# Four fused graph layers: the order of work at the end of layer 2, and where the column sums are taken

## The chip, the cores and the metric

The kernel runs on one core of one Trainium2 chip, as one launch. The metric is the device time of that launch in microseconds. An execution with the profiler on gives the trace; TensorE (PE), VectorE (DVE), ScalarE (ACT), GpSimd (POOL) and SyncE (SP) are the core's engines. Each works through its own list of instructions strictly in order and waits for semaphores where the program says so.

## The reference, cut to what matters

`x` is 3327 x 256, `adj` a 0/1 matrix of 3327 x 3327, both float32. Four layers follow each other, each with a residual and a layer norm (mean and variance over the 256 features, eps 1e-5):

```
x = layernorm(x + adj @ (x @ W) + b)                        # layer 1 (8 heads, as one product)
x = layernorm(x + L1(x, adj))                               # layer 2
x = layernorm(x + (adj != 0) @ (x @ W + b) / deg[:, None])  # layer 3, deg = column sums of adj
x = layernorm(x + norm(adj + I) @ ((x @ W1.T + b1) @ W2.T + b2))    # layer 4
```

and L1 of layer 2 is

```
attn_a = sigmoid([adj @ x, x] @ Wa.T + ba);  attn_b = sigmoid([adj @ x, x] @ Wb.T + bb)
h = x @ W_sa;  scores = (h @ a_left)[:, None] + (h @ a_right)[None, :]
e = where(adj != 0, exp(-leaky_relu(scores, 0.01)), 0);  attn = e / (sum(e, axis=1) + 1e-5)
sigmoid(attn_a * (attn @ h) + attn_b * (adj @ (x @ W_gcnb) + b_gcnb))
```

## The kernel before

The code counts layers from 0: its `layer1` is layer 2 above, and its `layer2`, which begins at the place of interest, is layer 3. Rows are padded to 26 blocks of 128 (NB = 26). Transposed adjacency stays on chip in 8 bit (`adj_t`). `x` is held in float32 (`x32`) and, for the big products, as a pair of float16 tiles, high part and remainder (`xs`; `xs2` is a second buffer for the first 14 blocks of the next layer). The high part is ScalarE's (`x_high`, L437), the remainder VectorE's (`x_low`, L1036); one call converts two blocks, and a layer has Q = 13 of them.

Layer 2 goes over the target nodes in seven chunks of columns (c = 0 to 6), six of 512 and a last one of 256, each with 13 steps (q) of two source blocks. In a step TensorE does `plain_step` (adj @ x, 8 matmuls, L800, three steps ahead) and `weighted_step` (12 matmuls with the attention weights, L817). The weights of a step are made on the way: exponentials on ScalarE (L450), a mask on VectorE (L1200), the high part on ScalarE (`high`, L509), the remainder on VectorE (`low`, L1210), in a ring of four buffers (WRS = 4): `high` of step g waits until weighted step g-4 is done. So ScalarE and VectorE run up to three steps ahead.

What has been summed for a chunk is copied off PSUM by ScalarE (`take_z` L545, `take_ut` L552) and finished during the next chunk, in units of two blocks, 13 in all (0 to 12). Unit u goes through:

- TensorE, `attention_products(u)` (L785, L787), which writes all of `quad` and so waits until unit u-1 is mixed, and until both copies of its chunk are there
- VectorE, `gate_dots` (L1219), then `unit_columns` (L1228 to L1239), which reads the products
- ScalarE, `tanh_gates` (L525)
- VectorE, `unit_coefs` (L1245, L1249)
- ScalarE, `weigh_plain` (L531)
- VectorE, `unit_mix` (L1257), whose semaphore is `mixed`
- ScalarE, `tanh_blocks` (L538)
- VectorE, `unit_residual` (L1265) with the norm's statistics (L1049, L1052)
- GpSimd, the inverse deviation, four small operations (L372 to L383)
- VectorE, `shift_rows` (L1079), whose semaphore `x_done` lets ScalarE convert the two blocks.

`unit_parts(n)` on ScalarE and VectorE is a table written by hand that says which of these stands at which step n = 13c + q; n from 91 (STEPS) on are the parts left over behind the last chunk. Units 10 and 11 belong to chunk 5 and unit 12 to chunk 6. The products of units 10 and 11 stand behind weighted steps 2 and 9 of chunk 6, those of unit 12 behind step 0 of the next layer's first chunk.

ScalarE also takes the column sums of `adj_t` for the next layer (`degrees(k)`, L518, k = 0 to 51): each reads half a block row, 1664 elements, and its accumulator gives the sum. SyncE waits for all 52 before it loads a bias into the same scratch buffer (L325). Nothing else but VectorE's reduction before the next layer's first products needs them.

Of the kernel before, what the change touches and what calls it, by code (L numbers as in the profile page):

```python
# [23 lines left out]
def four_graph_layers(nc, x, adj, w0, b0, w_sa, a_sa, w_gcn, b_gcn, wa, ba, wb, bb, w2, b2,  # L24
# [7 lines left out]
    NB = (N + P - 1) // P  # L32
# [3 lines left out]
    Q = NB // 2  # L36
    PAIRS = (Q - 1) // 2
    WIDE, NARROW = 512, 256
    CH = NP // WIDE + 1
    HALVES = NP // NARROW  # L40
# [3 lines left out]
    XS = 2.0 ** 11  # L44
# [8 lines left out]
    STEPS = Q * CH  # L53
# [14 lines left out]
    with ctx:  # L68
        def sb(name, shape, dt):
            return ctx.enter_context(nc.sbuf_tensor(name, shape, dt))  # L70
# [7 lines left out]
        xs = sb("xs", [P, NB, 2, D], F16)  # L78
# [108 lines left out]
        def wait(eng, s, value):  # L187

            if isinstance(value, int) and value <= 0:
                return  # L190
            eng.wait_ge(s, value)
# [56 lines left out]
        def widths(c):  # L248

            return WIDE if c < CH - 1 else NARROW  # L250
# [168 lines left out]
        def _(act):  # L419
# [91 lines left out]
            def degrees(k):  # L511

                m, part = divmod(k, 2)
                if k == 0:
                    act.wait_ge(cols_pool, 6)
                    act.wait_ge(adj_kept, Q * HALVES)
                wait(act, deg_part, k)
                a.activation(spill[:, :], adj_t[:, m, part * (NP // 2):(part + 1) * (NP // 2)],  # L518
                             ACT.Copy, accum_out=degp[:, part * NB + m:part * NB + m + 1]).then_inc(deg_part, 1)

            def tanh_gates(unit):

                two = slice(unit % 2 * 2, unit % 2 * 2 + 2)
                act.wait_ge(gate_pre, unit + 1)
                a.activation(gate[:, two, :], gate[:, two, :], ACT.Tanh, scale=0.5).then_inc(gate_tanh, 1)  # L525
# [14 lines left out]
            def take_z(c):  # L540

                width = widths(c)
                act.wait_ge(z_done, Q * (c + 1))
                act.wait_ge(prod_done, NB + 4 * c)
                a.activation(zt[:, :, 0:width], PZ[:, :, 0:width], ACT.Copy).then_inc(zt_ready, 1)  # L545

            def take_ut(c):

                width = widths(c)
                act.wait_ge(step_done, Q * (SW1 + c + 1))  # L550
                act.wait_ge(prod_done, NB + 4 * c)
                a.activation(ut[:, :, 0:width], PA[:, :, 0:width], ACT.Copy).then_inc(ut_ready, 1)  # L552
# [14 lines left out]
            def unit_parts(n):  # L567

                c, q = divmod(n, Q)
                if c > 0:  # L570
                    first_unit, second_unit = 2 * (c - 1), 2 * (c - 1) + 1
                    if q == 9:
                        tanh_gates(first_unit)
                    if q == 11:
                        weigh_plain(first_unit)
                if c > 1:
                    first_unit, second_unit = 2 * (c - 2), 2 * (c - 2) + 1
                    if q == 0:
                        tanh_blocks(first_unit)
                    if q == 3:  # L580
                        tanh_gates(second_unit)
                    if q == 5:
                        weigh_plain(second_unit)
                    if q == 7:
                        tanh_blocks(second_unit)

            def layer1():
                take_zt(pairs[0], SW1, NB - 4, WIDE)
                for n in range(0, STEPS):
                    c, q = divmod(n, Q)  # L590
                    high(n)
                    if n + 2 < STEPS:
                        exponentials(n + 2)
                    if c == 0:
                        if q == 0:
                            middle_blocks()
                        if q == 1:
                            cap(GROUPS[1], GROUPS[2])
                        if q == 8:
                            last_blocks()  # L600
                    if c > 0 and q == (2 if c == 1 else 1):
                        take_z(c - 1)
                    if c > 0 and q == 3:
                        take_ut(c - 1)
                    unit_parts(n)
                    if c == CH - 2 and q % 2 == 0:
                        act.wait_ge(x_done, NB + q + 2)
                        x_high(xs2, q // 2, XS)
                    k = 8 * c + q - 4
                    if 4 <= q < 12 and c > 0 and k - 8 < 2 * NB:  # L610
                        degrees(k - 8)
            layer1()
            take_z(CH - 1)
            take_ut(CH - 1)

# [6 lines left out]
            def layer2(c, cp, width):  # L623
                if first(c):
                    later(EARLY, Q - 3, 2 * NB - 6)
                    for k in range(8 * (CH - 1), 2 * NB):
                        degrees(k)
                    for n in range(STEPS, STEPS + 6):
                        unit_parts(n)
                    later(Q - 3, Q - 2, 2 * NB - 4)  # L630
                    unit_parts(STEPS + 7)
                    tanh_gates(HALVES - 1)
                    weigh_plain(HALVES - 1)
                    later(Q - 2, Q - 1, 2 * NB - 2)
                    tanh_blocks(HALVES - 1)
                    later(Q - 1, Q, 2 * NB)
                    return
                else:
                    take_zt(pairs[cp], SW2 + c, 2 * NB + 4 * (c - 1), WIDE)
                    if c > 1:  # L640
                        take_turned(2 * c - 3)
                    if c < CH - 1:
                        take_turned(2 * c - 2)
# [310 lines left out]
        def _(dve):  # L954
# [77 lines left out]
            def x_low(dest, q, base, scale):  # L1032

                two = bass.ds(2 * q, 2)
                dve.wait_ge(hi_done, base + q + 1)
                v.scalar_tensor_tensor(out=dest[:, two, 1, :], in0=x32[:, two, :], scalar=scale, in1=dest[:, two, 0, :],  # L1036
                                       op0=ALU.mult, op1=ALU.subtract).then_inc(xs_ready, 1)
# [175 lines left out]
            def gate_dots(unit):  # L1213

                for b in range(2):
                    blk = 2 * unit + b
                    for side in range(2):
                        wait(dve, xab_dots, 2 * blk + side - 1)
                        v.scalar_tensor_tensor(out=t[:, side, :], in0=x32[:, blk, :], scalar=1.0,  # L1219
                                               in1=vrow[:, side, :], op0=ALU.mult, op1=ALU.mult,  # L1220
                                               accum_out=xab[:, blk % 4, side:side + 1]).then_inc(xab_dots, 1)
# [47 lines left out]
            def unit_parts(n):  # L1269

                c, q = divmod(n, Q)
                if 0 < c < CH:
                    first_unit, second_unit = 2 * (c - 1), 2 * (c - 1) + 1
                    if q == 4:
                        gate_dots(first_unit)
                    if q == 7:
                        unit_columns(first_unit)
                    if q == 9:
                        unit_coefs(first_unit)
                    if q == 10:  # L1280
                        gate_dots(second_unit)
                    if q == 11:
                        unit_mix(first_unit)
                if c > 1:
                    first_unit, second_unit = 2 * (c - 2), 2 * (c - 2) + 1
                    if q == 0:
                        unit_residual(first_unit)
                    if q == 1:
                        unit_columns(second_unit)
                    if q == 2:  # L1290
                        shift_rows(2 * first_unit, HALVES + first_unit, 0)
                    if q == 3:
                        unit_coefs(second_unit)
                    if q == 5:
                        unit_mix(second_unit)
                    if q == 7:
                        unit_residual(second_unit)
                    if q == 9:
                        shift_rows(2 * second_unit, HALVES + second_unit, 1)
# [12 lines left out]
                    x_low(xs2, n % Q // 2, 2 * Q, XS)  # L1312

            for q in range(EARLY, Q - 3):
                x_low(xs, q, 2 * Q, XS)
            for n in range(STEPS, STEPS + 5):
                unit_parts(n)
            gate_dots(HALVES - 1)
            unit_parts(STEPS + 5)  # L1320
            unit_columns(HALVES - 1)
            x_low(xs, Q - 3, 2 * Q, XS)
            unit_parts(STEPS + 7)
            unit_coefs(HALVES - 1)
            unit_parts(STEPS + 9)
# [137 lines left out]
```

## Time and profile before

| | us |
|---|---|
| median of 3 runs (lowest, highest) | 987.66 (987.61, 988.39) |
| profiled execution | 986.38 |
| its span, first to last instruction | 984.6 |
| TensorE matmuls busy | 907.0 (92% of the span) |
| VectorE busy | 619.8 (63%) |
| ScalarE busy | 435.3 (44%) |
| GpSimd busy | 83.1 (8%) |
| 52 column sums (L518), ScalarE | 81.9 |

Busy shares are means over the whole span. The slices of the page and the waits of a stretch say where an engine that is busy on the mean stands still, and a row of the timeline shows in brackets for how long its engine was idle before it and whose work ended that. Where a row starts before the one above it has ended, the two are pipelined; the distance between starts is then what an instruction takes.

### The profile page before, as it was taken

How to read it: one execution, taken by the hardware profiler on the slowest of the kernel's cores; microseconds unless marked ns; L12 is line 12 of the kernel's file. 1: busy time of each engine (PE TensorE's matmuls, PEld its weight loads, DVE VectorE, ACT ScalarE, POOL GpSimd, SP SyncE). 2: the span in 40 equal slices, each digit the busy share in tenths (PEclk: the TensorE clock that was granted, in tenths of full speed). 3: DMA queues.
4: the chain of work that ended last, by engine and by line, in shares of the span. 5: the costliest groups of instructions: out<-in, count | busy, mean ns of one | idle time of the engine just before them, and what ended most of it. 6: DMA issues, size and time to landing. Idle time of an engine off the chain costs nothing. (4 is left out here: it accounts for less than half of the span.)

```text
span 984.6 us, 12997 instructions
## 1 busy us (share of the span) xinstructions
PE 907.0 (92%) x4964; PEld 506.3 (51%) x4964; DVE 619.8 (63%) x1494; ACT 435.3 (44%) x583; POOL 83.1 (8%) x184
## 2 busy tenths in 40 slices
PE   0659999999999999999999999996699999999995
PEld 0445555655454445554555455575345555585553
DVE  4777687777799567577675877663532343343556
ACT  3545242521466677686876868677200000010000
POOL 0000011001410000010100101000100000000112
PEclk9989999999999999999999999999799999999998
DMA  7885546440001001010010000000000000000012
GB/s 285 271 305 225 232 154 263 180 109 12 1 17 22 1 1 11 1 12 1 1 11 1 1 6 1 1 1 1 3 1 1 1 1 1 1 1 1 22 44 75
DMA packets 20776, 56.07 MB, mean 57 GB/s; under 512 B 7661, under 2 KB 16491, under 8 KB 17387
## 3 DMA queue, kind: packets, MB, share of 16 engines
q1 hardware_dynamic: 20714, 55.24, 16.8%
q8 instruction: 39, 0.64, 0.3%
q14 instruction: 23, 0.19, 0.1%
HBM read 51.81 MB, written 3.42 MB: 56 GB/s over the span
## 5 line engine op out<-in xcount | busy, mean ns | idle before, releaser
L695 PE MATMUL sum<-adj_t,xs 128*128 128x512 fp8e4 (+1 forms) x1064 | 245.1, 367 | 0.0
L817 PE MATMUL sum<-zone,xs 128*128 128x512 f16 (+1 forms) x1092 | 232.0, 364 | 1.7 <-DVE zone L1210 1.7
L1210 DVE TENSOR_TENSOR zone<-zone 128x1024 f16<-128x1024 f32 (+1 forms) x91 | 104.3, 1147 | 102.7 <-ACT zone L509 102.5
L817 PEld LDWEIGHTS sum<-zone,xs 128*128 128x128 f16 x1092 | 106.7, 98 | 114.2 <-issue 2.1
L800 PE MATMUL sum<-adj_t,xs 128*128 128x512 fp8e4 (+1 forms) x728 | 158.9, 364 | 0.0
L1042 DVE CAST adj_t<-quad 128x512 fp8e4<-128x512 bf16 x169 | 111.0, 684 | 48.2 <-PE quad L684 47.4
L695 PEld LDWEIGHTS sum<-adj_t,xs 128*128 128x128 f16 x1064 | 98.8, 99 | 77.0
L509 ACT ACTIVATE zone<-zone 128x1024 f16<-128x1024 f32 (+1 forms) x91 | 90.1, 990 | 107.2 <-PE sum L817 96.4
L1200 DVE SCALAR_TENSOR_TENSOR zone<-zone,columns,adj_t 128x512 f32<-128x512 f32 (+1 forms) x182 | 120.7, 705 | 0.2
L450 ACT ACTIVATE zone<-slb,columns 128x512 f32<-128x512 f32 (+1 forms) x182 | 114.5, 677 | 0.7
L684 PE MATMUL quad<-idb,zone 128*128 128x128 bf16 x676 | 69.7, 230 | 46.4 <-ACT zone L426 36.8
L800 PEld LDWEIGHTS sum<-adj_t,xs 128*128 128x128 f16 x728 | 71.1, 98 | 74.3
L426 ACT ACTIVATE zone<-zone 128x3328 bf16<-128x3328 f32 x26 | 77.1, 2969 | 55.8 <-PE quad L684 35.1
L684 PEld LDWEIGHTS quad<-idb,zone 128*128 128x128 bf16 x676 | 51.3, 102 | 86.0 <-issue 27.1
L372 POOL TENSOR_TENSOR little<-little 128x2 f32<-128x2 f32 x52 | 17.8, 342 | 811.8 <-DVE little L1052 797.4
L695 PE MATMUL sum<-adj_t,zone 128*128 128x512 fp8e4 (+1 forms) x392 | 82.5, 364 | 0.0
L518 ACT ACTIVATE spill<-adj_t 128x1664 bf16<-128x1664 fp8e4 x52 | 81.9, 1574 | 0.1
L941 PE MATMUL sum<-adj_t,zone 128*128 128x512 fp8e4 (+1 forms) x364 | 75.8, 364 | 0.0
L648 ACT ACTIVATE slb<-quad 128x512 f32<-128x512 f32 x13 | 7.8, 597 | 133.9 <-PE quad L873 133.9
L433 ACT ACTIVATE zt<-sum 128x1024 f32<-128x1024 f32 (+1 forms) x14 | 13.5, 962 | 116.5 <-PE sum L695 116.5
L695 PEld LDWEIGHTS sum<-adj_t,zone 128*128 128x128 f16 x392 | 38.3, 98 | 38.1
L941 PEld LDWEIGHTS sum<-adj_t,zone 128*128 128x128 f16 x364 | 35.6, 98 | 36.2
(144 smaller groups left out, 740.1 us busy)
## 6 DMA issues: line engine op xcount, KB each, us to landing
zone<-in_adj_dram SPq DMA_DIRECT2D x25, 1663.5 KB, 8.5
out_dram<-x SPq DMA_DIRECT2D x6, 512.0 KB, 2.9
x<-in_x_dram SPq DMA_DIRECT2D x2, 1024.0 KB, 7.9
slb<-sl_rows SPq DMA_DIRECT2D x6, 256.0 KB, 4.2
zone<-in_adj_dram SPq DMA_DIRECT2D x1, 1455.6 KB, 10.0
x<-in_x_dram SPq DMA_DIRECT2D x1, 1152.0 KB, 8.2
sl_rows<-columns SPq DMA_DIRECT2D x26, 0.5 KB, 6.4
bias<-in_L_gnn_b_dram SPq DMA_DIRECT2D x3, 128.0 KB, 3.9
```

The costliest lines, as they stand in the source:

```text
L426: a.activation(rawb[:, 2 * hp + s, :], raw[:, s, :], ACT.Copy, accum_out=rowsum[:, bass.ds(2 * h + s, 1)]).then_inc(cast_done, 1)
L450: ins = a.activation(wf[:, g % WFS, mi, 0:width], slb[:, c % 2, 0:width], ACT.Exp, scale=-0.99, bias=wbias[:, 2 * q + mi:2 * q + mi + 1])
L509: a.activation(wr[:, g % WRS, 0, :, 0:width], wf[:, g % WFS, :, 0:width], ACT.Copy).then_inc(w_high, 1)
L518: a.activation(spill[:, :], adj_t[:, m, part * (NP // 2):(part + 1) * (NP // 2)], ACT.Copy, accum_out=degp[:, part * NB + m:part * NB + m ...
L684: ins = nc.tensor.transpose(turned[:, bank, mi * NARROW + j * P:mi * NARROW + (j + 1) * P], blockm, idb[:, :])
L695: ins = mm(bank[:, f, 0:width], parts[:, 2 * q + mi, part, f * P:(f + 1) * P], adj_t[:, 2 * q + mi, start:start + width], start=(is_first ...
L800: ins = mm(PZ[:, f, 0:width], xs[:, 2 * q + mi, part, f * P:(f + 1) * P], adj_t[:, 2 * q + mi, c * WIDE:c * WIDE + width], start=(q == 0 a ...
L817: ins = mm(PA[:, f, 0:width], xs[:, 2 * q + mi, part, f * P:(f + 1) * P], wr[:, g % WRS, wpart, mi, 0:width], start=(q == 0 and mi == 0 an ...
L941: ins = mm(pairs[u % 2][:, at // WIDE, 0:w], us[:, 2 * q + mi, part, :], adj_t[:, 2 * q + mi, start + at:start + at + w], start=(first(q) ...
L1042: v.tensor_copy(adj_t[:, bass.ds(2 * q, 2), bass.ds(h * NARROW, NARROW)], turned[:, (hp + qp) % 2, 0:WIDE].rearrange("p (m n) -> p m n", m ...
L1200: ins = v.scalar_tensor_tensor(out=wf[:, g % WFS, mi, 0:width], in0=wf[:, g % WFS, mi, 0:width], scalar=wcap[:, 2 * q + mi:2 * q + mi + 1] ...
L1210: v.tensor_tensor(wr[:, g % WRS, 1, :, 0:width], wf[:, g % WFS, :, 0:width], wr[:, g % WRS, 0, :, 0:width], ALU.subtract).then_inc(w_low, 1)
```

## The change

Two things on ScalarE and one on VectorE; no operation is added or removed.

- The 52 column sums are spread otherwise: before, eight in each of chunks 1 to 6 (steps 4 to 11) and four behind the last chunk; after, seven in chunk 0 (steps 6 to 12), nine in each of chunks 1 to 5 (steps 4 to 12), none later.
- On ScalarE, behind the last step: `tanh_blocks(10)`, then `take_z`, `tanh_gates(11)`, `weigh_plain(11)`, then `take_ut`; the x conversions 7 to 9 and on follow. Before: both copies, conversions 7 to 9, four column sums, and then these parts.
- On VectorE, behind the last step: `unit_columns(11)`, `unit_residual(10)`, `shift_rows(10)`, `unit_coefs(11)`, `gate_dots(12)`, `unit_mix(11)`, then `x_low` 7 to 10, `unit_columns(12)` and on as before. Before: `x_low` 7 to 9 first, then unit 10's residual, unit 11's columns and so on, and `x_low` 10 behind `unit_columns(12)`.

```diff
@@ -606,11 +606,15 @@
                     if c == CH - 2 and q % 2 == 0:
                         act.wait_ge(x_done, NB + q + 2)
                         x_high(xs2, q // 2, XS)
-                    k = 8 * c + q - 4
-                    if 4 <= q < 12 and c > 0 and k - 8 < 2 * NB:
-                        degrees(k - 8)
+                    if c == 0 and q >= 6:
+                        degrees(q - 6)
+                    if 0 < c < CH - 1 and q >= 4:
+                        degrees(7 + 9 * (c - 1) + q - 4)
             layer1()
+            unit_parts(STEPS)
             take_z(CH - 1)
+            unit_parts(STEPS + 3)
+            unit_parts(STEPS + 5)
             take_ut(CH - 1)
@@ -623,10 +627,6 @@
             def layer2(c, cp, width):
                 if first(c):
                     later(EARLY, Q - 3, 2 * NB - 6)
-                    for k in range(8 * (CH - 1), 2 * NB):
-                        degrees(k)
-                    for n in range(STEPS, STEPS + 6):
-                        unit_parts(n)
                     later(Q - 3, Q - 2, 2 * NB - 4)
                     unit_parts(STEPS + 7)
                     tanh_gates(HALVES - 1)
@@ -1312,14 +1312,16 @@
                     x_low(xs2, n % Q // 2, 2 * Q, XS)
+            unit_parts(STEPS + 1)
+            unit_parts(STEPS)
+            unit_parts(STEPS + 2)
+            unit_parts(STEPS + 3)
+            gate_dots(HALVES - 1)
+            unit_parts(STEPS + 5)
             for q in range(EARLY, Q - 3):
                 x_low(xs, q, 2 * Q, XS)
-            for n in range(STEPS, STEPS + 5):
-                unit_parts(n)
-            gate_dots(HALVES - 1)
-            unit_parts(STEPS + 5)
+            x_low(xs, Q - 3, 2 * Q, XS)
             unit_columns(HALVES - 1)
-            x_low(xs, Q - 3, 2 * Q, XS)
             unit_parts(STEPS + 7)
             unit_coefs(HALVES - 1)
             unit_parts(STEPS + 9)
```

## Rows read from the trace of the kernel before

**Rows 1.** The page's second part: TensorE's busy tenths in 40 slices of 24.6 us.

```profile
PE   0659999999999999999999999996699999999995
```

**Rows 2.** Waits, 600 to 720 us: who for whom, total us, times, longest.

```profile
PE quad L785 <- DVE zone L1257: 17.5, 3, 14.3
```

**Rows 3.** Timeline of TensorE: start us, us, line, operation, count, [idle before, releaser].

```profile
652.32 1.11 PE L785 MATMUL quad<-wg,zt 128*128 128x258 f32 x4 [1.57 <-DVE zone L1257]
...
672.88 1.11 PE L785 MATMUL quad<-wg,zt 128*128 128x258 f32 x4 [1.55 <-DVE zone L1257]
...
675.57 1.03 PE L787 MATMUL quad<-wsa,ut 128*128 128x257 f32 x4
...
681.24 1.89 PE L695 MATMUL sum<-adj_t,zone 128*128 128x512 fp8e4 x8
697.47 2.06 PE L785 MATMUL quad<-wg,zt 128*128 128x258 f32 x4 [14.35 <-DVE zone L1257]
...
702.94 10.52 PE L695 MATMUL sum<-adj_t,zone 128*128 128x512 fp8e4 x48
...
717.62 7.07 PE L695 MATMUL sum<-adj_t,xs 128*128 128x512 fp8e4 x32
```

**Rows 4.** Windows: stretch, length, busy us of PE, PEld, DVE, ACT, POOL; PEclk; DMA.

```profile
670.00:680.00 10.00, 8.45 (x62) 7.19 (x60) 3.40 (x10) 4.71 (x9) 0.00 (x0) 1.00 0.01 2
...
698.00:700.00 2.00, 2.00 (x6) 1.58 (x5) 0.00 (x0) 0.00 (x0) 0.00 (x0) 0.50 0.00 0
```

**Rows 5.** Timeline of VectorE, 651 to 715 us.

```profile
651.30 0.88 DVE L1257 SCALAR_TENSOR_TENSOR zone<-quad,little,zone 128x256 f32<-128x256 f32 x2 [0.57 <-ACT zone L531]
...
690.64 0.76 DVE L1265 SCALAR_TENSOR_TENSOR x<-zone,x 128x256 f32<-128x256 f32 x2 [6.16 <-ACT zone L538]
...
692.05 0.41 DVE L1052 BATCH_NORM_AGGREGATE little<-little 128x2 f32<-128x6 f32 x2
...
694.09 0.73 DVE L1079 TENSOR_SCALAR x<-x,little 128x256 f32<-128x256 f32 x2 [0.55 <-POOL little L383]
694.74 0.16 DVE L1245 TENSOR_SCALAR little<-little 128x4 f32<-128x4 f32 x1
...
695.07 0.42 DVE L1219 SCALAR_TENSOR_TENSOR t<-x,vrow 128x256 f32<-128x256 f32 x1
...
696.45 0.88 DVE L1257 SCALAR_TENSOR_TENSOR zone<-quad,little,zone 128x256 f32<-128x256 f32 x2
...
703.22 0.16 DVE L1232 SCALAR_TENSOR_TENSOR little<-quad,little 128x4 f32<-128x4 f32 x1 [5.82 <-PE quad L787]
...
704.10 0.67 DVE L1036 SCALAR_TENSOR_TENSOR xs<-x,xs 128x512 f16<-128x512 f32 x1
...
714.92 0.69 DVE L1036 SCALAR_TENSOR_TENSOR xs<-x,xs 128x512 f16<-128x512 f32 x1 [0.70 <-ACT xs L437]
```

**Rows 6.** Timeline of ScalarE, 647 to 696 us.

```profile
647.81 1.57 ACT L518 ACTIVATE spill<-adj_t 128x1664 bf16<-128x1664 fp8e4 x1
...
681.44 0.60 ACT L552 ACTIVATE ut<-sum 128x512 f32<-128x512 f32 x1 [3.33 <-PE sum L817]
...
695.19 0.91 ACT L531 ACTIVATE zone<-zone,little 128x256 f32<-128x256 f32 x2 [2.21 <-DVE little L1249]
```

**Rows 7.** Timeline of ScalarE at the edge between chunks 1 and 2.

```profile
377.20 1.06 ACT L509 ACTIVATE zone<-zone 128x1024 f16<-128x1024 f32 x1 [1.81 <-PE sum L817]
```

**Rows 8.** Timeline of VectorE and TensorE in chunk 0: step 12's weights, their use.

```profile
310.92 1.23 DVE L1210 TENSOR_TENSOR zone<-zone 128x1024 f16<-128x1024 f32 x1 [0.17 <-ACT zone L509]
...
324.25 2.75 PE L817 MATMUL sum<-zone,xs 128*128 128x512 f16 x12
```

**Rows 9.** Waits of VectorE, 658.9 to 672.8 us.

```profile
DVE zone L1210 <- ACT zone L509: 4.6, 3, 3.6
```

**Rows 10.** Timeline of GpSimd, 662 to 665 us: the trip for unit 9.

```profile
662.47 0.35 POOL L372 TENSOR_TENSOR little<-little 128x2 f32<-128x2 f32 x1 [27.55 <-DVE little L1052]
...
664.29 0.32 POOL L383 TENSOR_TENSOR little<-columns,little 128x2 f32<-128x2 f32 x1
```

## The prediction

> **What bounds the kernel now.** I read the page's forty slices first: behind the start TensorE stands at nine tenths or more in every slice but two of 6, between 664 and 714 us, and nearly the last [rows 1]. So a change elsewhere is worth only what it does to TensorE, and the place to look is the end of the second layer. The view of waits between 600 and 720 us names one thing: TensorE stood 17.5 us in three places before the attention products (L785), each time for VectorE's mix (L1257), once for 14.3 us [rows 2]. The timeline of TensorE gives the places: units 10, 11 and 12, whose products start at 652.32, 672.88 and 697.47 us after 1.57, 1.55 and 14.35 us of rest [rows 3]. Those 1.9 us belong to the long rest too.
>
> Why 14.35 us: unit 12's products need the mix of unit 11. VectorE did that mix at 696.45, behind the residual of unit 10 at 690.64, for which it stood 6.16 us waiting for ScalarE's tanh (L538) [rows 5]. ScalarE had first to copy the last sums (681.44, released by TensorE's last weighted product) [rows 6], then three x conversions and the four column sums left over, at 1.57 us each. VectorE itself sat on the x conversions (x_low), which need ScalarE's, before it came to unit 10.
>
> **The change, part by part**, in the time of the profiled execution: span 984.6, run 986.38; the median of the three runs shown is 987.66, so 1.3 above it, and I take the gain off the median.
>
> *Column sums.* Work stays 52 sums. Chunk 0 gets 7 (from step 6), chunks 1 to 5 nine each instead of eight, the narrow chunk 6 none instead of eight, the end none instead of four. The twelve added in wide chunks I cost at nothing. In chunks 1 to 5 the ninth sits after step 12's exponentials, where ScalarE then rests 1.81 us for TensorE before its next conversion [rows 7]; the sum is 1.57 [rows 6]. (The edges of chunks 2 to 4 have the same 1.81, that of chunk 5 has 1.92.) ScalarE also runs three steps ahead of TensorE there, by the ring of four weight buffers, so a shortfall of a few tenths would be made up. In chunk 0, step 12 has its weights at 310.92+1.23 = 312.15 and TensorE uses them at 324.25 [rows 8]: margin 12.1. In front of that conversion stand six new sums, 9.4 us (10.6 at 1.76 with the accumulator read), even if none hid in ScalarE's rests. Without cover, all twelve would cost 12 x 1.57 = 18.8: that end is a rival below.
>
> *Chunk 6 without sums.* TensorE's rest before unit 10 followed a sum on ScalarE at 647.81 [rows 6], but VectorE had only 0.57 of idle before its mix at 651.30 [rows 5]: gain 0.57 at most. I take 0.6 (the sum's whole 1.57 is the other end, no gain the lower). Then VectorE is the chain up to unit 11's rest; from 659 to the mix of unit 10 it waited for ScalarE's conversions 4.6 us in three pieces, the first, 3.6, is TensorE's own pace, so 1.0 goes, and 0.2 for a tanh (a read of the same view, not shown) [rows 9]. The rest there was 1.55: gain 1.0 to 1.55, taken 1.2. Products of unit 11 start 1.8 earlier, at 671.1, with 0.3 of rest left.
>
> *The end.* New order on VectorE: columns 11, residual 10, shift 10, coefficients 11, gate dots 12, mix 11, and only then the x conversions. On ScalarE: tanh 10, copy z, tanh gates 11, weigh 11, copy u. Step by step in the old clock of time (shift all by -1.8 at the end):
> - unit 11's products end at 675.57+1.03 = 676.60 [rows 3]; VectorE reads them 0.12 later, as 703.10 to 703.22, and the columns take 0.88 (703.22 to 704.10) [rows 5]: 677.60. In the old order the columns lay beside GpSimd's trip; now they are ahead of it, the price of this order is those 0.88.
> - residual 10 to mix 11: 690.64 to 696.45 = 5.81 [rows 5]: residual and statistics 1.41 up to the aggregate (692.05), 2.04 through GpSimd to the shift at 694.09, 0.65 shift, 0.33 coefficients (694.74 to 695.07), 1.38 dots. Tanh 10 is long done, since nothing but the conversion of step 12 is ahead of it. The mix starts at 683.41.
> - mix 0.88, and 0.14 to TensorE (697.33 to 697.47): 684.43.
> - ScalarE's weighing hangs on the coefficients: 695.19 against a residual at 690.64, plus 0.91 [rows 6]: 683.06, then copy u, 0.60 [rows 6]: 683.66. This is a wait added: copy u, which TensorE needs for unit 12, and the x conversions behind it, now queue behind the weighing. It lands 0.6 before the mix ends, so costs nothing.
> - TensorE itself would be there at 681.24+1.7 = 683.0 [rows 3]: 1.4 of rest remains instead of 14.35.
>
> Unit 12 thus starts at 684.43 instead of 697.47: 13.0. With a rest that short I take the clock to stay at 2.4 GHz, as it did at 670 to 680 [rows 4]: 1.9 more.
>
> GpSimd's trip is bounded from both sides. From its first operation to the end of its last it took 2.14 us at 662.47, with VectorE's masks beside it [rows 10], and 1.5 in the trip inside the 2.04 above. After the change VectorE waits during the trip, so I take the short one; the other end is +0.6. The Trainium skill (GPSIMD Engine Reference, Specifications) says that GpSimd shares its SBUF interfaces with VectorE and contends with VectorE instructions of two SBUF inputs. By it the trip is the short one here, and the two rows agree in direction; with the long one the time would be 0.6 higher.
>
> *What is late next.* The x conversions 7 to 10 move behind the mix, done by some 687 (four of 0.6 on each engine), while TensorE has six steps on earlier data, 10.4 us, before it needs step 7. The last conversion, step 12's, ended at 715.6 and TensorE came to it at 717.62 + 3 x 1.73 = 722.8 [rows 3, 5]: 7.2 of margin. The chain from unit 12's products to it is the same as before, with one conversion less, so the margin stays. SyncE's load of b31, which waits for the last sum, moves from 690 to some 628 and lands in a buffer nobody uses then. From there to the end everything shifts with TensorE.
>
> Sum: 0.6 + 1.2 + 13.0 + 1.9 = 16.7; 987.66 - 16.7 = **970.9**, span about 967.9.
>
> **Rivals.**
> *The clock still falls* in the 1.4 us of rest. For it: the engine has been in 256-column pieces and rests twice before; against it: two rests of 1.57 and 1.55 left 1.00 [rows 4]. It gives back 1.9: 972.8. The Trainium skill (TensorE: Matmul & The Clock Gate, HAM oscillation) says that idle gaps between matmuls make the gate put the engine back to half its clock. By that rule the old 14.35 costs the clock, and the trace agrees (0.50); taken for the rest that remains, it would make the time 972.8.
> *The end's chain is longer than I add it*: the long GpSimd trip, a semaphore step or two more, and no gain before unit 10 or 11, because VectorE has the same amount to do there. Price up to 0.6 + 1.8: 973.3.
> *No rest remains* (the old order's tenths vanish): another 1.4 off, 969.5.
> *The sums bind ScalarE in the wide chunks* (the other side). Place: steps 4 to 12 of each chunk, where ScalarE does a conversion 0.96, exponentials 1.23 and a sum 1.57, 3.8 of the 4.3 that a step takes TensorE (all in the same timeline), with tanh and weighing on top. If it ran out of its three steps of lead, every added sum would stand before TensorE: 18.8 - 16.7 = 2.1 slower, 989.8. It decides from a lead of zero; the rest of 1.81 after each chunk's step 12 [rows 7] and the unbroken nines [rows 1] say that the lead is regained in every chunk.
>
> **How the numbers follow.** Forecast 78 in 100, clock 6, longer chain 8, no rest 5, sums binding 3. The range 969.0 to 973.6 takes in the first four (0.5 beyond the one with no rest, and 0.3 beyond the longest chain). A measurement can tell 0.2%, 2 us, from no change: every case but the last is over 14 us faster, so faster 0.96, same 0.01, slower 0.03.
>
> **What would show it.** TensorE's waits at L785 fall from 17.5 to about 2.7 us (1.0, 0.3, 1.4); unit 12's products take 3.6 us at a clock of 1.00; VectorE's order after its last weight tile is columns, residual, shift, mix, with one wait for GpSimd of about 1.6; TensorE has no new rest before 640 us; ScalarE no sum after 630. Wrong would be: a rest before any weighted product in chunks 1 to 5, a rest of TensorE at step 7 to 12 of the next layer, or copy u ending after the mix.

## The result, and the profile after

The changed kernel takes 970.25 us (median of 4 runs, 968.87 to 971.71) against 987.63 (986.70 to 988.39): ratio 0.9825, 95% interval 0.9808 to 0.9842. The forecast was 970.9, with a range of 969.0 to 973.6. The profiled execution took 970.26 with a span of 968.5.

The forty slices of the changed kernel: the two slices of 6 are gone [rows 1].

```profile
PE   0649999999999999999999999999999999999995
```

The waits between 600 and 720 us (who for whom, total, times, longest). TensorE's 17.5 us in three places [rows 2] have become 2.1 in two. ScalarE now waits longest for TensorE's weighted products (19.4 us) and VectorE for ScalarE's conversions (17.4); these are engines with time to spare, and the 2.1 us are all that TensorE stands still there.

```profile
PE quad L785 <- DVE zone L1257: 2.1, 2, 1.2
```

TensorE's timeline at the same places as in [rows 3]: the first products of units 10, 11 and 12, and the next layer behind them.

```profile
652.90 1.11 PE L785 MATMUL quad<-wg,zt 128*128 128x258 f32 x4 [0.87 <-DVE zone L1257]
...
671.81 1.11 PE L785 MATMUL quad<-wg,zt 128*128 128x258 f32 x4
...
683.27 1.11 PE L785 MATMUL quad<-wg,zt 128*128 128x258 f32 x4 [1.21 <-DVE zone L1257]
...
686.83 10.52 PE L695 MATMUL sum<-adj_t,zone 128*128 128x512 fp8e4 x48
```

The window in which unit 12's products run: the clock column (the one behind POOL) is at 1.00, against 0.50 in [rows 4]; it is 1.00 too from 682 to 684, where the rest lies.

```profile
684.00:686.00 2.00, 2.00 (x11) 1.74 (x10) 1.60 (x4) 1.07 (x3) 0.00 (x0) 1.00 0.00 0
```

And VectorE's timeline, the new chain from unit 11's products to its mix, to be read against [rows 5]. The residual at 676.53 no longer waits for the tanh; up to the mix at 682.25 VectorE is idle in two places only, for the products and for GpSimd.

```profile
675.65 0.16 DVE L1232 SCALAR_TENSOR_TENSOR little<-quad,little 128x4 f32<-128x4 f32 x1 [3.31 <-PE quad L787]
...
676.53 0.74 DVE L1265 SCALAR_TENSOR_TENSOR x<-zone,x 128x256 f32<-128x256 f32 x2
...
679.89 0.73 DVE L1079 TENSOR_SCALAR x<-x,little 128x256 f32<-128x256 f32 x2 [1.63 <-POOL little L383]
...
682.25 0.87 DVE L1257 SCALAR_TENSOR_TENSOR zone<-quad,little,zone 128x256 f32<-128x256 f32 x2
```

**A common zero.** The spans of the two profiles differ by 16.1 us and the medians by 17.4. The difference arises ahead of anything changed: this is the first product of layer 2 in the two timelines of TensorE, before and after.

```profile
265.43 1.89 PE L800 MATMUL sum<-adj_t,xs 128*128 128x512 fp8e4 x8
```

```profile
266.71 1.89 PE L800 MATMUL sum<-adj_t,xs 128*128 128x512 fp8e4 x8
```

The changed kernel's profiled run came there 1.28 us later; by 98 us, while the adjacency is still being loaded, the lateness is there (the same quad transposes at 96.99 and 98.27). Over the twelve kernels of this study the start of layer 2 lies anywhere from 265.4 to 267.8. So below each profile is also compared by its **rest of the span**, the span less the start of layer 2 (the time behind that start, not idle time): 984.6 - 265.4 = 719.2 before, 968.5 - 266.7 = 701.8 after, 17.4 less, which is what the medians say.

### The profile page after: what moved, and what is told of

Its sections match the earlier page's. It is cut to its first block and busy times, and to the rows that moved or that the text cites. A ratio compares the mean times of both kernels' runs of the same rounds, so it can differ in the third digit from the quotient of the medians.

```text
span 968.5 us, 12997 instructions
## 1 busy us (share of the span) xinstructions
PE 906.0 (94%) x4964; PEld 505.9 (52%) x4964; DVE 618.7 (64%) x1494; ACT 435.2 (45%) x583; POOL 83.1 (9%) x184
## 5 line engine op out<-in xcount | busy, mean ns | idle before, releaser
L433 ACT ACTIVATE zt<-sum 128x1024 f32<-128x1024 f32 (+1 forms) x14 | 13.5, 962 | 118.1 <-PE sum L695 118.1
```

## The experiments

| kernel | median us (range, n) | ratio to before (95%) | rest of the span | TensorE's rests before units 10, 11, 12 |
|---|---|---|---|---|
| before | 987.63 (986.70-988.39, 4) | 1 | 719.2 | 1.57, 1.55, 14.35 |
| after | 970.25 (968.87-971.71, 4) | 0.9825 (0.9808-0.9842) | 701.8 | 0.87, none, 1.21 |
| order at the end alone | 972.72 (971.99-973.59, 4) | 0.9842 (0.9828-0.9857) | 704.2 | 1.57, 1.55, 1.22 |
| sums alone | 978.81 (978.37-979.30, 4) | 0.9904 (0.9889-0.9918) | 710.3 | 0.87, none, 8.10 |
| VectorE's order alone | 987.28 (986.51-989.35, 10) | 0.9989 (0.9980-0.9999) | 719.2 | 1.58, 1.56, 14.29 |
| tanh 10 first alone | 983.79 (982.59-986.17, 7) | 0.9958 (0.9947-0.9970) | 715.7 | 1.57, 1.55, 10.04 |
| before, rest filled | 985.76 (984.92-986.88, 8) | 0.9976 (0.9966-0.9986) | 717.2 | 1.57, 1.55, 0.97 |
| after, mix 11 first | 969.48 (967.77-970.20, 5) | 0.9810 (0.9792-0.9827) | 700.3 | 0.87, none, none |
| the same, and mix 9 earlier | 967.31 (966.62-969.06, 4) | 0.9795 (0.9777-0.9812) | 699.7 | 0.20, none, none |
| after, 52 sums more | 1000.18 (1000.10-1000.27, 2) | 1.0125 (1.0102-1.0148) | 731.0 | see text |
| after, 20 more, steps 4-7 | 974.98 (974.52-975.23, 4) | 0.9866 (0.9849-0.9882) | 706.2 | 0.87, none, 1.22; four more in text |
| after, 20 more, steps 9-12 | 971.03 (970.56-971.87, 4) | 0.9828 (0.9811-0.9845) | 703.3 | 0.86, none, 1.21 |

Each ratio is against runs of the kernel before made beside it. A rest of TensorE delays what follows by some 0.15 us more than its number, since matmuls that follow each other without one overlap by that much; on VectorE it is some 0.08.

### Which half of the change pays

**The order at the end alone.** Against the kernel after:

```diff
-                    if c == 0 and q >= 6:
-                        degrees(q - 6)
-                    if 0 < c < CH - 1 and q >= 4:
-                        degrees(7 + 9 * (c - 1) + q - 4)
+                    k = 8 * c + q - 4
+                    if 4 <= q < 12 and c > 0 and k - 8 < 2 * NB:
+                        degrees(k - 8)
...
                     later(EARLY, Q - 3, 2 * NB - 6)
+                    for k in range(8 * (CH - 1), 2 * NB):
+                        degrees(k)
```

> Only the order at the end is changed; the column sums stay where they were in chunks 1 to 6, and the last four stand on ScalarE behind the x conversions 7 to 9. My theory: the order at the end is worth what the step 'the end' said, 13.0 us of rest and 1.9 us of clock; the rests before units 10 and 11 stay at 1.57 and 1.55, the one before unit 12 is 1.2 to 1.5, and the time is some 972.5 (14.5 to 15.5 below before). The four sums now delay the conversions 10 to 12, which have 7 us of margin, so cost nothing. Rival, the moved sums are what counted: then the rest before unit 12 stays above 6 us and the time is above 978.

Measured 972.72. The three waits of TensorE add up to 4.3 us, and the last is that of the changed kernel to a hundredth: the order alone removes 13.1 of the 14.35 us and the slow products with them. The four sums stood on ScalarE at 686.2 to 692.9, between conversions 9 and 10, and made nobody late: from unit 12's products to the end the two kernels take the same 285.2 to 285.3 us. The rival, that the sums were what counted, falls.

**The sums alone.** Against the kernel before, only `degrees` is moved as in the change.

> Only the column sums are moved into chunks 0 to 5; the order at the end is that of before. My theory: ScalarE's tanh of unit 10 comes four sums (6.7 us) earlier, but still behind both copies and three conversions, and VectorE's residual behind its three conversions: rest before unit 12 about 8 us, of unit 10 0.9, of unit 11 none, the clock falls at the end of the rest and costs 1 to 2 us. Time some 979 (8 to 9 below before). Rival, the sums were the whole queue: rest under 3 us and a time near 972. Rival, the sums bind ScalarE in the wide chunks: new rests of TensorE between 330 and 640 us.

Measured 978.81, as expected. TensorE's timeline:

```profile
690.44 2.06 PE L784 MATMUL quad<-wg,zt 128*128 128x258 f32 x4 [8.10 <-DVE zone L1256]
...
695.67 8.58 PE L694 MATMUL sum<-adj_t,zone 128*128 128x512 fp8e4 x39
```

The rest is 8.10 us and the products still take 5.2 us. There was no new rest of TensorE between the start of layer 2 and 650 us, so the twelve sums added to wide chunks cost nothing. The two halves alone give 15.0 and 8.9 us by the rest of the span (719.2 - 704.2, 719.2 - 710.3), together 17.4: they overlap, because both take away the same wait of unit 12, and only the 2.4 us before units 10 and 11 are the sums' own.

**VectorE's order alone.** Against before, the second hunk on VectorE of the change and nothing else.

> Only VectorE's order at the end is changed; ScalarE's order and sums are those of before. My theory: VectorE was waiting for ScalarE's tanh of unit 10 at 690, whatever stood in front of it, so nothing moves: rest before unit 12 14.3 us, time 987.6 within 0.2%. Rival, VectorE's conversions in front of unit 10 were the block: the rest falls by several us and the time to below 984.

Measured 987.28, and its rest of the span is that of before to a tenth (719.2): nothing moved, as expected. VectorE ended unit 11's columns some sixteen microseconds earlier and then stood at the residual (its timeline, in which all is 2.4 us later for the late start):

```profile
679.90 0.15 DVE L1239 RECIPROCAL little<-little 128x2 f32<-128x2 f32 x1
693.02 0.76 DVE L1265 SCALAR_TENSOR_TENSOR x<-zone,x 128x256 f32<-128x256 f32 x2 [12.96 <-ACT zone L538]
```

So with ScalarE's order as it was, VectorE's conversions ahead of unit 10 were no block; the next run shows them as one once the tanh is out of the way.

**The tanh of unit 10 first, alone.**

```diff
             layer1()
+            unit_parts(STEPS)
             take_z(CH - 1)
             take_ut(CH - 1)
...
-                    for n in range(STEPS, STEPS + 6):
+                    for n in range(STEPS + 1, STEPS + 6):
                         unit_parts(n)
```

> The kernel before with one edit: ScalarE's tanh of unit 10 stands ahead of the copies of the last sums; the sums, the rest of ScalarE's order and all of VectorE's stay. My theory, of a queue in which each link is late by itself: VectorE then stands at its own three conversions until 684.5 in the old clock of time and does unit 10's residual there instead of at 690.6; but unit 11's tanh gates still stand behind the four column sums (690.2), so the coefficients come at 690.5, the mix ends at 693.1 and unit 12's products start at 693.2 instead of 697.5: 4.3 us less rest, some 983.4. Rival, the tanh of unit 10 was the one block: the rest falls by 6 us or more (the residual's 6.2), to 981.5 or less. Rival, the order inside the queue does not matter as long as the sums are in it: nothing moves.

Measured 983.79, and a rest of 10.04 us, 4.3 less. The products behind it took 6.27 us, against 5.47 before, so that only 3.5 of the 4.3 show in the rest of the span; the expectation had left the price of the clock as it was. VectorE's timeline shows the two links that then bind, one behind the other: its own conversions, held by ScalarE's, with unit 10's residual right behind them at 686.47, and then ScalarE's tanh gates behind the four sums.

```profile
684.65 1.90 DVE L1037 SCALAR_TENSOR_TENSOR xs<-x,xs 128x512 f16<-128x512 f32 x3 [7.75 <-ACT xs L437]
...
692.50 0.17 DVE L1246 TENSOR_SCALAR little<-little 128x4 f32<-128x4 f32 x1 [1.84 <-ACT little L525]
```

With this the 14.35 us are a queue of several links. In rest of TensorE before unit 12, one link taken out gives 0 (VectorE's order) or 4.3 us (the tanh), the sums give 6.3, and both orders together 13.1.

### The clock

**Before, with the rest filled.**

```diff
+            def fillers(count):
+                pe.wait_ge(ut_ready, CH)
+                for i in range(count):
+                    mm(PA[:, 0, 0:WIDE], xs2[:, 0, 0, 0:P], adj_t[:, 0, 0:WIDE], start=True, stop=True, skip_group_check=True)
...
-                    spots = {0: lambda: attention_products(HALVES - 1), 4: weight_sums}
+                    spots = {0: lambda: (fillers(62), attention_products(HALVES - 1)), 4: weight_sums}
```

> The kernel before, with 62 matmuls of 512 columns added on TensorE in front of unit 12's products, into a PSUM tile that is free by then; their result is used by nobody, and they fill the rest of 14.35 us with 13.4 us of work. It prices the clock alone. My theory: unit 12's products then take 3.6 us instead of 5.47 at a granted clock of 1.00, and the time is 1.9 us below before (985.7), though TensorE has more to do. Rival, the slow start of the products is not the clock: they still take over 5 us, and the time is that of before or more.

Measured 985.76, and 2.0 us off the rest of the span, with 13.5 us more work on TensorE:

```profile
683.80 13.54 PE L896 MATMUL sum<-adj_t,zone 128*128 128x512 fp8e4 x62
698.31 1.11 PE L785 MATMUL quad<-wg,zt 128*128 128x258 f32 x4 [0.97 <-DVE zone L1263]
...
701.87 4.48 PE L695 MATMUL sum<-adj_t,zone 128*128 128x512 fp8e4 x20
```

The products take 3.56 us, at a clock of 1.00. So the 1.9 us at the end of the old rest go with the granted clock, and they come back whether the rest is shortened or filled.

### What was left, and a faster version

**Mix 11 first.** Against the kernel after:

```diff
+            gate_dots(HALVES - 1)
             unit_parts(STEPS + 1)
-            unit_parts(STEPS)
-            unit_parts(STEPS + 2)
             unit_parts(STEPS + 3)
-            gate_dots(HALVES - 1)
             unit_parts(STEPS + 5)
+            unit_parts(STEPS)
+            unit_parts(STEPS + 2)
```

> The changed kernel, with unit 12's dots on VectorE ahead of unit 11's columns, and unit 11's coefficients and mix ahead of unit 10's residual and shift, so that GpSimd's trip and the dots are out of the chain from unit 11's products to unit 12's. My theory: the mix of unit 11 ends some 3 us before TensorE comes to unit 12, the last rest of 1.21 goes, and the time falls by 1.2 to 1.3 to about 969. Rival, something else holds TensorE there (ScalarE's copy of u): the rest stays near 1 us.

The rest before unit 12 is gone: the mix ends at 680.09 and TensorE comes at 682.86, so ScalarE's copy of u, the rival, does not hold it either. The rest of the span falls by 1.5 us (701.8 to 700.3); the median by 0.8, within the scatter of the runs. Of the chain from unit 11's products to its mix, the trip through GpSimd (2.0 us) now lies behind the mix and the dots (1.4 us) ahead of it, in the time in which VectorE waits for the products.

**Mix 9 earlier as well.** In the narrow chunk, unit 10's dots two steps later and unit 9's weighing one step earlier:

```diff
-                    if q == 4:
+                    if q == (6 if c == CH - 1 else 4):
                         gate_dots(first_unit)
...
-                    if q == 5:
+                    if q == (4 if c == CH - 1 else 5):
                         weigh_plain(second_unit)
```

> As the one before, and in the narrow chunk unit 10's dots on VectorE two steps later and unit 9's weighing on ScalarE one step earlier, so that unit 9's mix ends before TensorE comes to unit 10. My theory: the rest of 0.87 there goes too, another 0.8 to 0.9 us, to about 968.2. Rival: the dots, now in step 6, make VectorE late for unit 10's chain, and a rest before unit 11 takes its place.

The rest before unit 10 falls from 0.87 to 0.20 (I had expected none), none appears before unit 11, and the rest of the span falls by another 0.6. The median is 967.31, 2.9 below the change and 20.3 below before: the fastest version of this study. By the rest of the span it is 2.1 and 19.5; the runs of this version and of the one before it overlap (966.62 to 969.06, 967.77 to 970.20), so what the second step gives is read from the profiles alone.

### How much room ScalarE has in a wide chunk

The prediction put the twelve added sums at nothing for two reasons: ScalarE rests 1.8 us where the ninth sum goes, and it runs three steps ahead. The first held, as ScalarE's row at the edge between chunks 1 and 2 in the changed kernel shows, to be read against the 1.81 in [rows 7]. The next three runs ask about the second.

```profile
378.49 1.06 ACT L509 ACTIVATE zone<-zone 128x1024 f16<-128x1024 f32 x1 [0.24 <-PE sum L817]
```

**52 sums more**, each sum of the kernel after taken twice in its place.

> The changed kernel with each of the 52 column sums taken twice on ScalarE (the second gives the same value again), 7 more in chunk 0 and 9 more in each of chunks 1 to 5. It asks how much room ScalarE has in a wide chunk. My theory: it is busy some 48 of a chunk's 63 us, and 9 sums of 1.57 bring that to 62, at the edge; TensorE rests little or not at all, 0 to 6 us in all, so a fraction of the 82 us added. Rival, ScalarE had no room left with nine sums: the whole of the 71 to 82 us shows.

Measured 1000.18, 30 us more, not 0 to 6. My addition for one chunk (48 + 14 = 62 of 63 us) left out what an in-order queue does: the waits of TensorE (250 to 720 us) are mostly for copies that ScalarE had to make for it (zt, 10.8 us, and ut, 6.6) and for mixes (8.6). For a weight tile there is only the 1.7 us at the start of layer 2 that before has too. The longest, 7.4, is at the edge behind chunk 0, which has 14 sums in place of 7: the margin of 12.1 that the prediction read there [rows 8] is that of a weight tile, not of the copy that comes next.

```profile
PE sum L801 <- ACT zt L546: 10.8, 5, 7.4
PE quad L786 <- DVE zone L1258: 8.6, 10, 1.5
```

**20 sums more at steps 4 to 7** of chunks 1 to 5.

> The changed kernel with twenty of the column sums taken twice: four more in each of chunks 1 to 5 (steps 4 to 7), none more in chunk 0. It asks where the room of ScalarE ends, after 52 more cost 30 us. A sum behind another takes 1.72 us, so a chunk holds 6.9 more, some 54 to 55 of 63 us. My theory: a lateness of about 5 us arises in steps 4 to 7, stays below the 13 us (three steps) that ScalarE runs ahead, and is made up in the rests around the edge of the chunk (1.8 and 4.9 us in the kernel before) before the copies of the last sums are due; TensorE's rests and the time stay as in the changed kernel, 970.3 within 0.2%. Rival, any sum beyond nine a chunk shows, since the in-order copies come late at the edge: 10 us or more above.

This expectation failed too: 974.98, 4.7 us more, though ScalarE was busy only 53.5 us of 63 (windows, 400 to 463 us). Nearly all of it is one kind of wait, before the products of the first unit in chunks 2 to 5 (waits of TensorE, 400 to 660 us; the fifth of them, 0.87, is the rest before unit 10 that the changed kernel has too):

```profile
PE quad L789 <- DVE zone L1261: 4.3, 5, 1.2
```

TensorE does those products behind weighted step 2, and they wait for a mix that stands at step 5 of ScalarE and VectorE, so the lead of three steps is used up by the place of the mix. In the changed kernel that mix ends 0.4 us before TensorE starts on the products. Of these, 0.14 is the time from the end of a mix to the start of the products that wait for it, so the margin is a quarter of a microsecond. This is VectorE's timeline of the changed kernel, chunk 2:

```profile
406.34 0.88 DVE L1257 SCALAR_TENSOR_TENSOR zone<-quad,little,zone 128x256 f32<-128x256 f32 x2 [0.47 <-ACT zone L531]
```

and TensorE's:

```profile
407.61 1.03 PE L785 MATMUL quad<-wg,zt 128*128 128x258 f32 x4
```

A second sum at step 4, 1.7 us, stands ahead of the weighing of that mix, and 0.7 to 1.2 us of it show each time. The doubled sums of steps 5 to 7 stand behind that weighing, and ScalarE had rested 4.4 us at the start of chunk 2 (399.07), so it had brought no lateness from the chunk before: the four waits are step 4's. No run doubled step 4 alone.

**The same 20 at steps 9 to 12**, the one condition being `2 if q > 8` in place of `2 if q < 8`.

> As the one before (twenty sums taken twice, four more in each of chunks 1 to 5), but the doubled ones stand at steps 9 to 12 instead of 4 to 7. The run before cost 4.7 us with five rests of about 0.9 us, each before the products of a chunk's first unit, which wait for the mix that VectorE does in its step 5. My new theory: the place counts, not the number; a sum at step 4 stands just ahead of the weighing of that mix, which has under a microsecond of margin, while behind step 8 the next thing that TensorE needs has 4 us and more. So the time goes back to the changed kernel's, 970.3 within 1 us, with no rest in chunks 1 to 5. Rival, the number counts (thirteen sums fill ScalarE in a chunk): again 4 us or more above, with the rests at the same products or at the first steps of the next chunk.

Measured 971.03, 0.8 above the change (its rest of the span 1.5 above), against 4.7 (4.4) with as many sums at steps 4 to 7. The first units' waits are gone. I had expected no rest in chunks 1 to 5, and there is one, 0.68 us before chunk 5's first weighted product, for ScalarE's copy of u. It accounts for 0.86 of the 1.5 us. The other 0.7 are the same wait, too short for the view to show it as a rest: at the edges into chunks 2, 3 and 4 the weighted product comes 5.39 to 5.40 us after the start of the plain products ahead of it, against 5.18 in the changed kernel, each time 0.05 or 0.06 us after the copy has ended. The first of them, TensorE and then ScalarE:

```profile
395.73 2.76 PE L821 MATMUL sum<-zone,xs 128*128 128x512 f16 x12
```

```profile
394.68 1.00 ACT L556 ACTIVATE ut<-sum 128x1024 f32<-128x1024 f32 x1
```

In the changed kernel this copy ends 1.7 us before it is used in chunks 2 to 4, and 1.2 in chunk 5. So the sums in a chunk may rise from 9 to 13 for 0.2 to 0.9 us a chunk, but not at step 4, and behind step 8 the copy of u is what they come up against next.

## Why the prediction was right, and where it was not

Each step by its own terms; positions of the changed kernel are given less the 1.28 us of late start:

- *Chunk 6, unit 10.* 0.6 expected, 0.70 measured (652.32 to 651.62). The order alone, with the sums in place, keeps the 1.57.
- *Chunk 6, unit 11.* 1.2 more expected and 0.3 us of rest left; measured 1.65 more and no rest shown (672.88 to 670.53). This is the term that was mis-sized, by 0.45. I had taken VectorE's waits out of its chain at the numbers in their brackets (1.2 of the 13.8 us up to the mix's end, which leaves 12.6); measured from the weight tile at 659.56 to the mix's end at 671.67 it is 12.1. The three waits (0.83, 0.20, 0.23) delayed what followed by 0.92, 0.28 and 0.31, since instructions without a wait between them overlap, and one pair of mask and remainder took 0.90 from start to start where it now takes 0.80, with no bracket at all. The mix still ends only 0.14 us before the products start, so TensorE has at most a tenth of a microsecond to gain there.
- *The end.* From unit 11's products to unit 12's 11.55 expected (24.59 before), 11.46 measured; 0.88 for columns, 3.36 from the residual to the shift, 2.36 on to the mix, 1.02 to TensorE. The rest left was 1.21 instead of 1.4. GpSimd's trip was the short one: 2.04 between the statistics and the shift, as in the row it was taken from [rows 5]. GpSimd's four operations took 1.52 us there, and 2.13 in the same trace in the trip for unit 9, beside VectorE's masks, so the two prices of the prediction are both found again. Copy u ended at 682.39 and the mix at 683.12, so the wait added there cost nothing, with 0.7 to spare (0.6 expected). 13.1 for this step, 13.0 expected.
- *The clock.* 1.9 expected, 1.91 measured (5.47 to 3.56); with the rest filled the products take the same 3.56 at 1.00, though they start as late as before. The rival that it falls in the rest that remains is out: 1.21 us left it at 1.00.
- *What is late next.* Nothing: the last conversion ended at 698.88 and TensorE came to its step at 706.7 (701.51 and three steps of 1.73), 7.8 us of margin against 7.2 [rows 3, 5]. No rest of TensorE between unit 12 and the last products of the kernel, where the old 2.6 us are unchanged.

The sum is 0.70 + 1.65 + 13.1 + 1.9 = 17.4, where 16.7 was forecast; of the 0.7, some 0.45 lie in unit 11's term and 0.1 each in unit 10's and the end's. The rival with no rest left, 969.5, was half true: the rest before unit 11 went, the one before unit 12 stayed.

- *The sums in wide chunks.* Cost nothing, as forecast. But the step's second reason, that ScalarE's three steps of lead would make up a shortfall, is wrong: at the mix of step 5 there is a quarter of a microsecond of margin, as read in chunk 2, and a second sum at step 4 showed there at once. The price of nothing did not rest on it: the change left step 4 as it was and put the new sum at step 12, in the rest that [rows 7] shows. Had the ninth sum stood ahead of step 5, the same argument would have passed it; that it did not stand there was luck as far as this reason goes. The margins for chunk 0 held: no rest there.

## What to carry to other kernels

A long rest of the bounding engine that ends in one wait may be a queue of several, each late by itself: read for each engine of the chain what stood in front of its part, and do not expect the whole of the wait from moving one of them. Here VectorE's order alone gave nothing, one tanh alone 3.5 us, the sums alone 8.9, and the whole change 17.4. ScalarE's room here was neither its idle share nor the depth of the ring; it was the margin of the next thing that another engine takes from its queue, a quarter of a microsecond at the mix of step 5 and 1.2 to 1.7 us at the copy of u. Before adding filler work to a queue, look for that next thing, and put the work behind it. Compare profiles from a common point behind the loads, if a microsecond matters.

## What the runs showed of the hardware

- A column sum takes ScalarE 1.57 us before a different operation, its accumulator read included, but 1.70 to 1.72 when the next is a sum too, which waits for the one before it (687.87 less 686.17 with the order at the end alone).
- The start of layer 2, behind the loading of the adjacency, differs by up to 2.4 us over the twelve profiled runs (265.4 to 267.8), more than three of the four terms that were forecast here (0.6, 1.2 and 1.9).
